# Linear attention in a six-layer stack: row groups for scores and values, one mask instruction a tile, normalisation on ScalarE

### What does this kernel compute?

```python
def _L0_attn_ref(x, Wqkv, bqkv, gamma_q, beta_q, gamma_k, beta_k, Wo, bo):
    H = 16
    def _kernel(x, gamma, beta):
        mean = x.mean(axis=-1, keepdims=True)
        std = jnp.std(x, axis=-1, ddof=1, keepdims=True)
        xn = (x - mean) / (std + 1e-06)
        return jnp.square(gamma * xn + beta)
    B, T, C = x.shape          # 16, 64, 128
    D = C // H                 # 8 channels a head
    q, k, v = jnp.split(x @ Wqkv + bqkv, 3, axis=2)
    kerq = _kernel(q, gamma_q, beta_q)   # then split into heads: b h t f
    kerk = _kernel(k, gamma_k, beta_k)
    kv = jnp.cumsum(jnp.einsum('bhtf,bhtg->bhtfg', kerk, vh), axis=2)
    out = jnp.einsum('bhtf,bhtfg->bhtg', kerq, kv)
    Z = 1.0 / (jnp.einsum('bhtf,bhtf->bht', kerq, jnp.cumsum(kerk, axis=2)) + 1e-06)
    return (out * Z[..., None]) ... @ Wo + bo
x = x + _L0_attn_ref(_layernorm(x), ...)
```

### What does the change do?

- Scores: four row groups of 32 channels (four heads each) replace the contraction over 128 channels, so `q_blk` holds 512 columns instead of 2048, and each row group writes a PSUM bank of its own. The four banks hold one tile, where two tiles had two banks each.
- `q_blk` is made by GpSimd alone, one instruction of 512 elements a partition; ScalarE's six copies a tile go.
- The mask is one instruction on 128 partitions, and `scores_m` no longer holds cross-batch zeros. Values: two row groups of 64 keys, one for each batch, in two banks.
- `(x - mean) * r` for q and k moves from VectorE to ScalarE as `r*x + shift`, with `shift = -mean*r` by one small VectorE instruction a group.
- TensorE's transposes of the last group come ahead of the scores of tile 1.

```diff
-        q_blk = [carve(3200 + 2048 * n, 2048) for n in range(2)]
+        q_blk = [carve(3200 + 512 * n, 512) for n in range(2)]
-        TBANKS = (2, 7)
-        scores_m = [carve(7296 + 2048 * n, 2048) for n in range(2)]
-        LSC, LPV, LHD, LTP, LOP = 3, 7, 0, 1, 2
+        TBANKS = (6, 7)
+        scores_m = [carve(4224 + 1024 * n, 1024) for n in range(2)]
+        LSC, LPV, LHD, LTP, LOP = 2, 6, 0, 0, 1
 # pe_lin
             def scores(t):
                 pe.wait_ge(l_blk, t + 1)
-                pe.wait_ge(l_blka, t + 1)
-                if t >= 2:
-                    pe.wait_ge(l_am, t - 1)
-                for n in range(2):
-                    for i in range(2):
-                        last = nc.tensor.matmul(ps[S * i:S * i + S, LSC + 2 * (t % 2) + n, :],
-                                                kerT[:, 1, 128 * t + S * i:128 * t + S * i + S],
-                                                q_blk[t % 2][:, H * S * i + 512 * n:H * S * i + 512 * n + 512],
+                if t:
+                    pe.wait_ge(l_am, t)
+                for i in range(2):
+                    for r in range(4):
+                        rows = slice(32 * r, 32 * r + 32)
+                        last = nc.tensor.matmul(ps[S * i:S * i + S, LSC + r, 0:4 * S],
+                                                kerT[rows, 1, 128 * t + S * i:128 * t + S * i + S],
+                                                q_blk[t % 2][rows, 4 * S * i:4 * S * i + 4 * S],
                                                 start=True, stop=True)
                 last.then_inc(l_sc, 1)
...
             transposes(2)
+            transposes(3)
             scores(1)
-            transposes(3)
...
                 for p in range(PAIRS):
                     j, s = p % 4, p // 4
-                    last = nc.tensor.matmul(ps[32 * j:32 * j + VW, LPV, 256 * s:256 * s + 256], v_lin[:, t, p, :],
-                                            scores_m[t % 2][:, 256 * p:256 * p + 256], start=(s == 0), stop=True,
-                                            skip_group_check=True)
+                    for i in range(2):
+                        half = slice(S * i, S * i + S)
+                        last = nc.tensor.matmul(ps[32 * j:32 * j + VW, LPV + i, 128 * s:128 * s + 128], v_lin[half, t, p, :],
+                                                scores_m[t % 2][half, 128 * p:128 * p + 128], start=(s == 0), stop=True,
+                                                skip_group_check=True)
 # act_lin: queries(t) and its calls are gone; the order is deviation(0), deviation(1), centred(0),
 # squares(0), deviation(2), centred(1), squares(1), deviation(3), centred(2), squares(2), centred(3), squares(3)
+            def centred(g):
+                ac.wait_ge(l_rs, g + 1)
+                for t in (2 * g, 2 * g + 1):
+                    for n in range(2):
+                        last = nc.scalar.activation(ker[t][:, D * n:D * n + D], ker[t][:, D * n:D * n + D], ACT.Identity,
+                                                    bias=shift2[:, t, n:n + 1], scale=std2[:, t, n:n + 1])
+                    last.then_inc(l_lin, 1)
...
 # pool_lin
-            for n in range(2):
-                nc.gpsimd.memset(scores_m[n], 0.0).then_inc(l_zero, 1)
-            po.wait_ge(l_zero, 2)
...
-                shape = [128, 2, POOL_HEADS, S]
+                shape = [128, 2, 4, S]
...
 # dve_lin, normed(g)
-                for t in (2 * g, 2 * g + 1):
-                    for n in range(2):
-                        last = nc.vector.tensor_scalar(ker[t][:, D * n:D * n + D], ker[t][:, D * n:D * n + D], mv[:, t, n, 0:1],
-                                                       std2[:, t, n:n + 1], ALU.subtract, ALU.mult)
-                    last.then_inc(l_lin, 1)
+                nc.vector.scalar_tensor_tensor(out=shift2[:, 2 * g:2 * g + 2, :], in0=mv[:, 2 * g:2 * g + 2, :, 0], scalar=-1.0,
+                                               in1=two, op0=ALU.mult, op1=ALU.mult).then_inc(l_rs, 1)
 # dve_lin, mask(t)
-                for i in range(2):
-                    half = slice(S * i, S * i + S)
-                    last = nc.vector.tensor_tensor(scores_m[t % 2][half, :].rearrange("k (h n) -> k h n", h=H)[:, :, half],
-                                                   ps[half, LSC + 2 * (t % 2):LSC + 2 * (t % 2) + 2, :].rearrange("k a (h n) -> k (a h) n", h=H // 2),
-                                                   causal[half, half].unsqueeze(1).broadcast_to([S, H, S]), ALU.mult)
-                last.then_inc(l_am, 1)
+                shape = [128, 4, 4, S]
+                nc.vector.tensor_tensor(scores_m[t % 2].rearrange("k (r h n) -> k r h n", r=4, h=4),
+                                        ps[:, LSC:LSC + 4, 0:4 * S].rearrange("k r (h n) -> k r h n", h=4),
+                                        causal.rearrange("k (r h n) -> k r h n", r=1, h=1).broadcast_to(shape), ALU.mult).then_inc(l_am, 1)
```

More of the change, by code:

```diff
@@ L60 @@
 AFTER = [LN_OF["lin"], LN_OF["gauss"]]
-C_IDENT, C_CAUSAL, C_HEAD, C_HL, C_HH, C_POS, C_BEFORE, C_OWN, C_END = 0, 128, 256, 272, 274, 276, 340, 404, 412
+C_IDENT, C_CAUSAL, C_HEAD, C_HL, C_HH, C_POS, C_BEFORE, C_OWN, C_END = 0, 128, 192, 196, 198, 200, 264, 328, 336
 def perceiver_kernel(nc, a, out):
@@ L79, in perceiver_kernel @@
         ident = consts[:, C_IDENT:C_IDENT + 128]
-        causal = consts[:, C_CAUSAL:C_CAUSAL + 128]
-        head_mask = consts[:, C_HEAD:C_HEAD + H]
+        causal = consts[:, C_CAUSAL:C_CAUSAL + S]
+        head_mask = consts[:, C_HEAD:C_HEAD + 4]
         hl_mask = consts[0:QROWS, C_HL:C_HL + 2]
@@ L151, in perceiver_kernel @@
         std2 = sb("std2", [128, TILES, 2])
+        shift2 = sb("shift2", [128, TILES, 2])
         g_w = sb("g_w", [128, TILES, E_])
@@ L182, in perceiver_kernel @@
         s_heads, s_rec, s_On, s_onTp, s_onT, s_op, s_x = (sem(n) for n in ("s_heads", "s_rec", "s_On", "s_onTp", "s_onT", "s_op", "s_x"))
-        l_qkv, l_tok, l_var, l_std, l_lin, l_kTp, l_kT, l_blk, l_blka, l_zero, l_sc, l_am, l_pv, l_ot, l_hd, l_on, l_onTp, l_onT, l_op, l_x = (
-            sem(n) for n in ("l_qkv", "l_tok", "l_var", "l_std", "l_lin", "l_kTp", "l_kT", "l_blk", "l_blka", "l_zero", "l_sc", "l_am", "l_pv", "l_ot", "l_hd", "l_on", "l_onTp", "l_onT", "l_op", "l_x"))
+        l_qkv, l_tok, l_var, l_std, l_lin, l_kTp, l_kT, l_blk, l_rs, l_sc, l_am, l_pv, l_ot, l_hd, l_on, l_onTp, l_onT, l_op, l_x = (
+            sem(n) for n in ("l_qkv", "l_tok", "l_var", "l_std", "l_lin", "l_kTp", "l_kT", "l_blk", "l_rs", "l_sc", "l_am", "l_pv", "l_ot", "l_hd", "l_on", "l_onTp", "l_onT", "l_op", "l_x"))
         g_lg, g_sub, g_ex, g_sel, g_selTp, g_selT, g_b2, g_arena = (
@@ L825, in perceiver_kernel @@
         LIN, MOE = LN_OF["lin"], LN_OF["moe"]
-        POOL_HEADS = 10
         kerT = carve(0, 2 * NTOK).rearrange("c (a n) -> c a n", a=2)
         v_lin = carve(2048, TILES * PAIRS * VW).rearrange("k (t p e) -> k t p e", t=TILES, p=PAIRS)
-        q_blk = [carve(3200 + 2048 * n, 2048) for n in range(2)]
+        q_blk = [carve(3200 + 512 * n, 512) for n in range(2)]
         ker = [(q_full, q_rest)[t // 4][:, 2 * D * (t % 4):2 * D * (t % 4) + 2 * D] for t in range(TILES)]
-        TBANKS = (2, 7)
-        scores_m = [carve(7296 + 2048 * n, 2048) for n in range(2)]
-        LSC, LPV, LHD, LTP, LOP = 3, 7, 0, 1, 2
+        TBANKS = (6, 7)
+        scores_m = [carve(4224 + 1024 * n, 1024) for n in range(2)]
+        LSC, LPV, LHD, LTP, LOP = 2, 6, 0, 0, 1
         def pe_lin(pe):
@@ L927, in squares @@
                                          ACT.Square, bias=betas[:, n:n + 1], scale=gammas[:, n:n + 1]).then_inc(l_kT, 1)
[L929 to L938, removed]
             def transposed(t):
@@ L947, in act_lin @@
             deviation(1)
+            centred(0)
             squares(0)
-            queries(0)
             deviation(2)
+            centred(1)
             squares(1)
-            queries(1)
             deviation(3)
+            centred(2)
             squares(2)
-            queries(2)
+            centred(3)
             squares(3)
-            queries(3)
             for t in range(TILES):
@@ L961, in act_lin @@
                     ac.wait_ge(l_hd, t)
-                nc.scalar.activation(o_raw[:, :, :].rearrange("r n q -> r (n q)"), ps[:, LPV, :], ACT.Copy).then_inc(l_ot, 1)
+                nc.scalar.activation(o_raw[:, :, :].rearrange("r n (i q) -> r i n q", i=2),
+                                     ps[:, LPV:LPV + 2, 0:4 * S].rearrange("r i (n q) -> r i n q", n=4), ACT.Copy).then_inc(l_ot, 1)
                 if t:
                     transposed(t - 1)
-                if t + 4 < TILES:
-                    queries(t + 4)
             act_std(ac, MOE, 0)
@@ L979, in pool_lin @@
                     po.wait_ge(l_sc, t - 1)
-                shape = [128, 2, POOL_HEADS, S]
-                nc.gpsimd.tensor_tensor(q_blk[t % 2].rearrange("c (i h n) -> c i h n", i=2, h=H)[:, :, 0:POOL_HEADS, :],
```

(9 more changed lines are left out.)

### Where does the old version spend its time?

How to read it: one execution, slowest core, us unless ns; L and a number is a source line. 1 busy time by engine, 2 the same in 40 slices (tenths; PEclk the granted TensorE clock), 3 DMA queues, 4 the chain that set the end, 5 groups by cost and what they waited for, 6 DMA issues and landing times.

```text
span 1239.8 us, 33856 instructions
## 1 busy us (share of the span) xinstructions
PE 1103.2 (89%) x13958; PEld 780.1 (63%) x13958; DVE 861.2 (69%) x1768; ACT 824.6 (67%) x1198; POOL 626.1 (50%) x566
## 2 busy tenths in 40 slices
PE   4599999999999995879998599999999999995644
PEld 2167777777777663348996277777777777774523
DVE  4677777777777757883115677777777777847567
ACT  2278888887888773634443288788887887774645
POOL 3757667776667502421112666677766677401400
PEclk9699999999999997878999699999999999996566
DMA  5854545445454330010113855454444445300000
GB/s 152 171 131 116 138 126 132 129 117 138 121 134 127 99 106 1 1 43 18 52 27 83 166 123 138 121 141 122 123 129 131 128 123 134 84 3 1 1 1 18
DMA packets 143467, 119.29 MB, mean 96 GB/s; under 512 B 47625, under 2 KB 128657, under 8 KB 143249
## 3 DMA queue, kind: packets, MB, share of 16 engines
q1 hardware_dynamic: 143312, 117.12, 37.1%
HBM read 34.70 MB, written 0.52 MB: 28 GB/s over the span
## 4 chain that ended last, share of the span: by engine, by line
PE 77%; DVE 10%; SPq 4%; ACT 2%; DMA 2%; issue 2%; POOL 1%; POOLq 0%; ACTq 0%; DVEq 0%
PE ps L440 18%; PE ps L414 16%; PE ps L428 15%; PE ps L394 7%; PE ps L388 5%; PE ps L1160 5%; PE ps L1148 3%; SPq L291 2%; DMA arena<-k_parts 2%; PE ps L455 1%; PE ps L862 1%; SPq L305 1%; ACT probs L588 1%; PE ps L377 1%; DVE arena L1482 1%
## 5 line engine op out<-in xcount | busy, mean ns | idle before, releaser
L669 DVE TENSOR_REDUCE row_max<-ps 128x1 f32<-128x401 f32 (+1 forms) x1024 | 577.1, 573 | 162.4 <-PE ps L414 140.6
L588 ACT ACTIVATE probs<-ps 128x1024 f32<-128x1024 f32 (+1 forms) x416 | 425.7, 1023 | 92.8 <-PE ps L428 82.8
L414 PE MATMUL ps<-arena,q_max 96*128 96x401 bf16 (+1 forms) x1024 | 349.2, 345 | 21.9 <-DMA arena<-k_parts 16.2
L440 PE MATMUL ps<-probs,v_sb 128*18 128x128 f32 x6656 | 263.2, 276 | 0.7 <-ACT probs L588 0.7
L428 PE MATMUL ps<-q_cur,arena 112*128 112x128 bf16 (+1 forms) x3328 | 256.4, 220 | 0.0
L428 PEld LDWEIGHTS ps<-q_cur,arena 112*128 112x128 bf16 (+1 forms) x3328 | 219.1, 99 | 37.0 <-issue 10.0
L764 POOL TENSOR_TENSOR k_rest<-k_rest,k_parts 128x512 f32<-128x512 f32 (+1 forms) x128 | 122.1, 954 | 169.9 <-ACT k_rest L572 168.9
L440 PEld LDWEIGHTS ps<-probs,v_sb 128*18 128x18 f32 x6656 | 146.6, 97 | 82.5 <-issue 71.5
L414 PEld LDWEIGHTS ps<-arena,q_max 96*128 96x128 bf16 x1024 | 101.9, 100 | 133.2 <-issue 106.8
L602 POOL TENSOR_TENSOR ctx_r<-ctxT,ctx_r 128x512 fp32r<-128x512 f32 x84 | 107.1, 1275 | 136.0 <-ACT ctx_r L596 136.0
L394 PE MATMUL ps<-w_v,ctxT 128*128 128x128 f32 (+1 forms) x832 | 130.1, 278 | 1.8 <-ACT v_sb L581 1.8
(11 more groups left out here) (239 smaller groups left out, 1090.0 us busy)
## 6 DMA issues: line engine op xcount, KB each, us to landing
arena<-k_parts SPq DMA_DIRECT2D x576, 128.0 KB, 2.7
ctxT<-in_ctx SPq DMA_DIRECT2D x96, 256.0 KB, 3.0
arena<-in_w SPq DMA_DIRECT2D x16, 256.0 KB, 2.8
arena<-k_parts SPq DMA_DIRECT2D x192, 16.2 KB, 1.9
q_compact<-q_parts SPq DMA_DIRECT2D x24, 128.0 KB, 2.4
arena<-in_ones SPq DMA_DIRECT2D x4, 400.2 KB, 9.9
ctxT<-in_ctx SPq DMA_DIRECT2D x32, 32.5 KB, 2.3
x_tok<-in_x SPq DMA_DIRECT2D x1, 512.0 KB, 4.0
```

Of the source, the lines that this page charges most:

```text
L414: nc.tensor.matmul(ps[:, max_bank(u, ahead), 0:n], q_max[b.par][:, p, :, :], k_stack[b.par][0:QROWS, p, c0:c0 + n], start=True, stop=True) ...
L440: last = nc.tensor.matmul(ps[32 * j:32 * j + VW, PVB, 128 * s:128 * s + 128], v_sb[b.par][0:KT[t], t, p, :], probs[0:KT[t], buf_of(b, t), ...
L588: nc.scalar.activation(probs[0:KT[t], buf_of(b, t), :].rearrange("k (a c) -> k a c", a=2), SC[buf_of(b, t)][0:KT[t], :, :], ACT.Exp).then_ ...
L669: nc.vector.tensor_reduce(row_max[:, j, p:p + 1], ps[:, max_bank(u, ahead), 0:MAX_PART[j][1]], axis=AX.X, op=ALU.max).then_inc(s_red, 1)
```

### What were the times without the change?

| | |
|---|---|
| median of 3 runs | 1238.59 us (1234.6 to 1243.39) |
| the profiled execution, own time | 1241.69 us |
| its span in the profile | 1239.8 us |
| busy: TensorE, its weight loads | 1103.2 us (89%), 780.1 us (63%) |
| busy: VectorE, ScalarE, GpSimd | 861.2 us (69%), 824.6 us (67%), 626.1 us (50%) |
| mean granted TensorE clock | 0.926 of full speed |
| the chain that ended last | TensorE 77%, VectorE 10%, SyncE's queue 4% |

### Faster or slower?

Run time went down by 0.87%.

The changed kernel takes 1227.38 us, median of six runs (1223.94 to 1231.05), against 1237.39 us for the kernel before in six runs: ratio 0.9913, 95% interval 0.9885 to 0.9941. By the ratio it is about 10.7 us faster; the two medians differ by 10.0 us.

What follows compares the result with a forecast made beforehand. The prediction took the linear-attention stage as bound first by VectorE's serial normalisation, then by TensorE tile by tile. Gains of 10.3 + 1.6 + 1.2, about 13 us, gave 1225.5 us, range 1219 to 1234 in 8 of 10.

Steps and rivals of the forecast that it cites:

- largest term: Front of the linear layer: moving four normalisation groups from VectorE to ScalarE finishes the first tile about 10.3 us earlier.
- The failed step: Front: VectorE's rows for four normalisation groups, about 10.3 us, were taken as the time that moving them would save.
- a ring through the single score buffer: Loop: mask, scores, projection and heads wait on each other in turn, about 3.65 us a tile against 3.97.
- the hand-over: Loop: a step between engines, put at 0.1 us of the about 3.65 us a tile.
- the end: After five turns of the loop: the seventh tile, bound by VectorE, gives another 1.2 us.
- The rival, row groups one after another: Scores: sixteen serial passes take 3.7 us, loop loses 17 us, kernel about 1245 us; no separate chance given.
- The term put at nothing: Front: sixteen normalisations on ScalarE, about 0.31 us each, fall into its gaps and add nothing to the sum.

### Why was the prediction close, and where a step of it failed?

**The outcome.** Forecast were 1225.5 us and a gain of 13 us; measured were 1227.38 us and about 10.7 us by the times, 12.1 us in the trace of the layer. The total held, inside its range; the reason given for its largest term did not, and that the total came so near was partly luck.

**The front: size nearly right, cause wrong.** The first tile was to finish 10.3 us earlier, because four groups of normalisation, 10.3 us of VectorE's rows, go to ScalarE, where they were to fall into gaps. From the layer's start to the end of the first tile's heads 9.3 us were saved (37.2 us to 27.8). But with the normalisation put back on VectorE in the changed kernel, the front to the first values matmul grew by only 0.6 us, and with it alone moved to ScalarE in the kernel before, where ScalarE still had its copies of q to make, the front lost only 2.4 of 32.4 us and the kernel was 1235.84 us against 1236.05. The failed step is the pricing: the rows' 10.3 us were taken as the instructions' cost, but sixteen of them cost about 4.5 us (1.12 us for four), and the rest was waiting for GpSimd.

**The main cause.** In the front of the kernel before, VectorE was held up behind GpSimd for 8.6 us, worked out as 2.35 - 1.11 behind a memset, 1.63 - 0.14, 2.87 - 1.12 and 5.22 - 1.12 behind copies of 2.33 us:

```profile
474.75 3.54 POOL L974 MEMSET arena<- 128x2048 f32 x2 [45.26 <-DVE x_tok L703]
...
476.60 2.35 DVE L342 TENSOR_SCALAR probs<-x_tok,mv,rstd 128x128 f32<-128x128 f32 x4
...
486.49 1.12 DVE L1014 TENSOR_SCALAR q_full<-q_full,mv,std 128x128 f32<-128x128 f32 x4
...
489.30 4.62 POOL L981 TENSOR_TENSOR arena<-arena,consts 128x1280 f32<-128x1280 f32 x2 [11.00 <-ACT arena L925]
...
490.02 1.63 DVE L1010 TENSOR_SCALAR std<-std 128x4 f32<-128x4 f32 x1
...
499.28 2.33 POOL L981 TENSOR_TENSOR arena<-arena,consts 128x1280 f32<-128x1280 f32 x1 [5.37 <-PE ps L862]
...
501.83 2.33 POOL L981 TENSOR_TENSOR arena<-arena,consts 128x1280 f32<-128x1280 f32 x1 [0.22 <-PE ps L862]
```

The first four normalisations (1.12 us) ran with GpSimd idle; the last four (5.22 us from 499.02) met two copies. With GpSimd's copies cut from 1280 to 512 elements, and nothing else of the change (six heads are left out of the copies, and the scores read other heads at the same size), the kernel before fell to 1232.58 us, ratio 0.9963 (0.9943 to 0.9983), and its front by 4.4 us, more than half of the 8.2 us that the whole change saves there. The memsets that go are another 1.24 us, read from the trace.

The Trainium skill, in "SBUF — State Buffer", section "Who interferes with whom", says that GpSimd shares a pair of SBUF ports with VectorE, held as an exclusive lock. A VectorE instruction in a fast two-port mode contends for it, and one with two inputs in SBUF contends with a GpSimd instruction that reads SBUF; in the two-port case whichever issues first has the pair for its whole instruction, and the other stands still. The trace agrees: an instruction on 128x4 that takes 0.14 us alone took 1.02 us beside a copy of 1.04 us.

**The parts overlap.** In the front either remedy alone removes much of the waiting, so their gains do not add. Taken back one by one in the changed kernel they cost the front 0.6 us (normalisation) and 1.7 us (long copies); taken back together, with the memsets, 5.8 us. From there, shortening the copies again and leaving out the memsets saves 5.2 of the 5.8 us, with the normalisation still on VectorE. Over the whole layer the overlap can't be seen: the losses there are 1.8, 2.8 and 5.8 us, because in the two single cases one more turn of the loop ran at a granted clock of 0.50 (4.84 us instead of 3.65).

What remains to 8.2 us, 2.4, was not tried by itself. The traces suggest TensorE's part. Before, the first tile's scores took 3.68 us at a granted clock of 0.50 (1.2 GHz), after TensorE had waited 4.11 us for VectorE, and the second tile's stood ahead of the last transposes. So both released copies late enough to fall on the last normalisation (5.22 us). In the changed kernel with normalisation, long copies and memsets taken back, its fast scores and new order left it at 1.11 us. ScalarE's copies of q, which no variant of the changed kernel has, may have a part.

**The loop: right, with small misses that cancel.** Forecast was a ring through the single score buffer of 3.65 us a tile against 3.97; measured were 3.65. The terms as put make 3.62 us. From heads to mask 0.73 us were measured where 0.85 had been put, for the hand-over 0.14 where 0.1, and for the scores 0.69 where 0.6. Five turns gave 1.6 us and the end 1.1, as against 1.6 and 1.2. Moving the projection ahead of the scores, with nothing taken away, cut the turn to 3.38 us: TensorE's 1.18 us saved on scores mostly became a wait for the mask (0.89 us a turn), and the order of the ring set the pace.

**The rival, row groups one after another: did not come.** Sixteen passes of 256 columns (two for each matmul of the code) took 0.69 us, 43 ns each; one after another they had been put at 0.23 us each, 3.7 us. Before, eight passes of 512 columns took 1.87 us. The Trainium skill, in "TensorEngine Tiling (Array Packing)", section "Key Properties", says that tiles of the array work independently and in parallel; the trace agrees.

**The term put at nothing.** The sum charged nothing for the normalisation on ScalarE, as it was to fall into that engine's gaps. In the chain of waits after the change its four groups are steps on the path into the loop, 5.5 us in all:

```profile
483.06 1.66 ACT q_full L928 x4
...
486.35 1.54 ACT q_full L928 x4
...
489.53 1.54 ACT q_rest L928 x4
...
492.86 0.77 ACT q_rest L928 x2
```

One instruction had been put at 0.31 us, from a copy with a scale alone of the same shape; with scale and bias it took 0.41 us (1.64 us for four). Here luck helped: the 10.3 us were too much for the normalisation, but two waits without a term in the sum went as well, 1.24 us behind a memset and 1.49 us of a small instruction behind a copy. So 9.3 of the 10.3 us came all the same.

### What carries over to other kernels?

Before a row's duration is taken as an instruction's cost, look for the same instruction elsewhere in the trace: here four took 1.12 us or 5.22 us, and the difference had GpSimd's instruction running beside it. Shortening the neighbour can be worth more than moving the instruction, and two remedies for one wait must not be priced as a sum. In a loop tied through one buffer, add up the ring rather than each engine's work, and move out of it whatever another order allows.

### What did the runs show of the hardware that was not expected?

How long VectorE waits does not depend on its own size: 128x4 instructions of 0.14 to 0.16 us took 1.02 us beside a 1.04 us copy and 2.04 us beside one of 2.33 us. Not all VectorE instructions wait. In the trace after the change, the statistics ran at their usual pace within the copies that began at 486.40:

```profile
486.56 0.49 DVE L995 BATCH_NORM_STATS2 st<-q_rest 128x6 f32<-128x128 f32 x2
```

The masks of the kernel before, which read PSUM, took 2.45 us for two both beside a copy (516.29) and without one (504.17), so its loop never showed what the front paid.
